# Attention gate on eight cores: mirrored blocks of own pairs from direct scores, turned by DMA as exponents

**Trace summary.** How to read it: one execution, slowest core, us unless ns; L and a number is a source line. 1 busy time by engine, 2 the same in 40 slices (tenths; PEclk the granted TensorE clock), 3 DMA queues, 4 the chain that set the end, 5 groups by cost and what they waited for, 6 DMA issues and landing times.

```text
span 429.2 us, 7008 instructions; the slowest of 8 cores (427.5 to 429.2 us)
## 1 busy us (share of the span) xinstructions
PE 402.4 (94%) x2210; PEld 201.1 (47%) x2210; DVE 359.8 (84%) x619; ACT 286.9 (67%) x619; POOL 137.5 (32%) x180
## 2 busy tenths in 40 slices
PE   5796999999999999999999999999999999999970
PEld 0132445444455454455454554555455455665540
DVE  3979667879889989999999999999787998448986
ACT  2767497787876868777877867756766876435500
POOL 3786322213122313132222213344344544232100
PEclk9988999999999999999999999999999999999995
DMA  7948322534444443444535344777897878745405
GB/s 211 236 81 137 73 50 49 89 60 74 75 73 75 74 75 67 81 75 73 97 54 98 69 79 75 123 124 126 260 165 124 143 129 139 121 73 98 76 0 195
DMA packets 37172, 43.97 MB, mean 102 GB/s; under 512 B 19408, under 2 KB 19472, under 8 KB 37136
## 3 DMA queue, kind: packets, MB, share of 16 engines
q0 software_dynamic: 16992, 30.94, 41.9%
q1 hardware_dynamic: 20144, 12.59, 12.0%
HBM read 6.42 MB, written 2.10 MB: 20 GB/s over the span
## 4 chain that ended last, share of the span: by engine, by line
PE 67%; DVE 13%; issue 7%; ACT 4%; DMA 3%; POOL 2%; SPq 2%; DVEq 0%; ACTq 0%; POOLq 0%
PE ps L1012 31%; PE ps L1046 29%; DVE cacc L799 4%; PE ps L1026 2%; DVE weight L819 2%; ACT e_ring L639 2%; DMA store<-xt 2%; DVE t_ring L779 2%; PE ps L1018 2%; POOL xTl L509 1%; DMA xl<-xTl 1%; DVE store L943 1%; DVE el_ring L787 1%; ACT eh_ring L634 1%; SPq L427 1%
## 5 line engine op out<-in xcount | busy, mean ns | idle before, releaser
L521 POOL DMA_DIRECT2D zsum<-e_ring x118 | 103.2, 899 | 245.0 <-ACT e_ring L639 212.2
L779 DVE SCALAR_TENSOR_TENSOR t_ring<-ps,shift 128x512 f32<-128x512 f32 x128 | 88.0, 688 | 42.5 <-PE ps L1012 32.1
L634 ACT ACTIVATE eh_ring<-t_ring 128x512 f16<-128x512 f32 x128 | 80.7, 631 | 44.9 <-DVE t_ring L779 32.5
L1012 PE MATMUL ps<-xh 128*128 128x512 f16 (+3 forms) x288 | 105.6, 368 | 5.3 <-DMA xl<-xTl 3.8
L614 ACT ACTIVATE store<-ps,nbias 128x512 f32<-128x512 f32 x128 | 86.7, 679 | 30.3 <-DVE weight L819 28.8
L1012 PE MATMUL ps<-xh,xl 128*128 128x512 f16 (+3 forms) x288 | 105.7, 368 | 0.0
L1012 PE MATMUL ps<-xl,xh 128*128 128x512 f16 (+3 forms) x288 | 105.7, 368 | 0.0
L1046 PE MATMUL ps<-eh_ring,xTl 128*128 128x512 f16 x256 | 97.3, 380 | 0.0
L1046 PE MATMUL ps<-eh_ring,xTh 128*128 128x512 f16 x256 | 97.3, 380 | 0.0
L1046 PE MATMUL ps<-el_ring,xTh 128*128 128x512 f16 x256 | 97.1, 379 | 0.0
L819 DVE SCALAR_TENSOR_TENSOR weight<-store,rz_row,weight 128x512 f32<-128x512 f32 x120 | 89.6, 747 | 0.8
(11 more groups left out here) (111 smaller groups left out, 286.0 us busy)
## 6 DMA issues: line engine op xcount, KB each, us to landing
zsum<-e_ring POOLq DMA_DIRECT2D x118, 256.0 KB, 3.3
store<-xt SPq DMA_DIRECT2D x8, 512.0 KB, 9.9
store<-xq SPq DMA_DIRECT2D x4, 512.0 KB, 9.7
out<-store SPq DMA_DIRECT2D x8, 256.0 KB, 3.0
xh<-xTh SPq DMA_TRANSPOSE x8, 3.2
xl<-xTl SPq DMA_TRANSPOSE x6, 3.1
w1T<-w1t SPq DMA_DIRECT2D x1, 64.0 KB, 12.0
w2T<-w2t SPq DMA_DIRECT2D x1, 64.0 KB, 11.5
```

The lines of the kernel that those rows point to most:

```text
L521: nc.gpsimd.dma_start(zsum[:, z_copy[v], cols(tile.blk)], e_ring[:, v % E_SLOTS, :], accum_op=ALU.add).then_inc(z_added[v % E_SLOTS], 16)
L634: nc.scalar.activation(eh_ring[:, v % RING, :], t_ring[:, v % EXPONENTS, :], ACT.Exp).then_inc(eh_done, 1)
L779: nc.vector.scalar_tensor_tensor(t_ring[:, tile.v % EXPONENTS, :], ps[:, tile.bank, :], float(2.0 ** (-2 * XS)), shift[:, cols(tile.blk)], ...
L1012: last = nc.tensor.matmul(wide(ps[:, slot, new:]), a[:, tile.row, k, :], channels(c, k, tile.blk * TPB + len(kept), TPB - len(kept)), star ...
```

**Starting point.**

- time, median of 3 runs: 431.86 us (431.35 to 432.05)
- the profiled execution: its time, and its span on the slowest core: 431.39 us, 429.2 us
- spans of the eight cores: 427.5 to 429.2 us
- PE, DVE, ACT, POOL busy: 402.4, 359.8, 286.9, 137.5 us
- `flipped`, L1026: transposes of 128x128 fp32: 96
- accumulating DMAs on `zsum`: 118 of 256 KB, 3.3 us from issue to landing

**Reference program.**

```python
def _L0_conv_ref(x, gamma, w1, b1, w2, b2):      # x (4, 256, 64, 64) f32
    mu = jnp.mean(x, axis=1, keepdims=True)
    var = jnp.var(x, axis=1, keepdims=True)
    x_norm = (x - mu) * jax.lax.rsqrt(var + EPS)
    x_flat = x_norm.reshape(B, C, H * W)
    correlation = jnp.einsum('bcn,bcm->bnm', x_flat, x_flat)   # symmetric
    attn = jax.nn.softmax(correlation, axis=-1)
    context = jnp.einsum('bcm,bnm->bcn', x_flat, attn).reshape(B, C, H, W)
    s = jnp.mean(context + x, axis=(2, 3))
    h = jax.nn.relu(s @ w1.T + b1)
    cw = jax.nn.sigmoid(h @ w2.T + b2)
    return x + gamma * (context * cw[:, :, None, None])
```

**Patch.** For each pair the direct scores are no longer copied and transposed. ScalarE takes from the same PSUM bank, after the two exponents of the direct tile, two more by row (fp16 into `fold_src`, fp32 into `fold_f32`), with the row's own bias and a row sum into `fold_z`; VectorE subtracts them for the low half; one DMA transpose for each tile (24 in all, 256 KB each) turns both halves into `fold_dst`, from which the mirrored context matmuls read. The mirrored tiles leave the list of tiles, so they need no bank, no `sub`, no two exponents of their own and no accumulating DMA; a step of this stage now has one score tile and two context tiles. The casts of `weight` move ahead. The sums of x over tokens go by a small DMA round trip over HBM and not by matmul. At the end the sums of the last block are gathered, inverted and spread one to two steps earlier (`rz_wide` in two buffers, three late tiles and not two), and the last context's first channel half is signalled apart. The cut diff (declarations of buffers and semaphores left out):

```diff
@@ -65,14 +65,19 @@
     own0 = None
     def add(kind, row, blk, t, pv=False, first=False, last=False, kept=(), taken=(), pair=None):
-        nonlocal v, o
+        nonlocal v, o, cx
         other = kind == "other"
+        if kind == "flip":
+            flips.append(Tile(None, kind, row, blk, t, None, cx, len(accs), first, last, None, (), (), pair, None, None))
+            cx += 1
+            return
         k = len(tiles)
         bank = k % RING if own0 is None else (k - own0) % (RING - 1)
-        tiles.append(Tile(k, kind, row, blk, t, v if pv else None, len(accs) if pv else None, first, last,
+        tiles.append(Tile(k, kind, row, blk, t, v if pv else None, cx if pv else None, len(accs) if pv else None, first, last,
                           o if other else None, kept, taken, pair, bank, holds.get(bank)))
         holds[bank] = tiles[-1]
         v += pv
+        cx += pv
         o += other
     columns = [b for i in range(QB) for b in (i, QB + i)]
...
@@ -96,23 +101,19 @@
         pairs += [(a + i, a + w + j) for a in range(0, QB, 2 * w) for i in range(w) for j in range(w)]
         w //= 2
-    for p in range(len(pairs) + 1):
-        if p < len(pairs):
-            i, j = pairs[p]
-            for t in range(TPB):
-                add("direct", i * TPB + t, j, t, True, t == 0, t == TPB - 1, pair=p)
-            accs.append(j)
-        if p >= 1:
-            i, j = pairs[p - 1]
-            for t in range(TPB):
-                add("flip", j * TPB + t, i, t, True, t == 0, t == TPB - 1, pair=p - 1)
-            accs.append(i)
+    for p, (i, j) in enumerate(pairs):
+        for t in range(TPB):
+            add("direct", i * TPB + t, j, t, True, t == 0, t == TPB - 1, pair=p)
+        accs.append(j)
+        for u in range(TPB):
+            add("flip", j * TPB + u, i, u, True, u == 0, u == TPB - 1, pair=p)
+        accs.append(i)
     own0 = len(tiles)
     for i in range(QB):
         for t in range(TPB):
             add("direct", i * TPB + t, i, t, True, t == 0, t == TPB - 1)
         accs.append(i)
-    return tiles, accs
+    return tiles, accs, flips, pairs
 def attention_gate_kernel(nc, xt, xq, gamma, w1t, b1, w2t, b2, out):
...
@@ -158,6 +164,16 @@
     sent = [v for v in z_copy if z_prior[v] is not None]
     blk_of = {tile.v: tile.blk for tile in by_v}
+    at_step = {}
+    for tile in by_v:
+        if tile.pair is None:
+            at_step.setdefault(tile.k + LAG, []).append(tile)
+        else:
+            at_step.setdefault(PAIR0 + (tile.pair + 1) * TPB + tile.t // 2, []).append(tile)
+    for tile in flips:
+        at_step.setdefault(PAIR0 + (tile.pair + 1) * TPB + (TPB + tile.t) // 2, []).append(tile)
+    assert [c.cx for k in sorted(at_step) for c in at_step[k]] == list(range(len(by_v) + len(flips)))
+
     def column(row):
         return place[row // TPB] * TPB + row % TPB
...
@@ -392,11 +431,17 @@
                 return zsum[:, z_copy[v], cols(blk_of[v])]
             return e_ring[:, v % E_SLOTS, :]
+        def used(v):
+
+            return pv_done, by_v[v].cx + 1
+
+        def folded(tile):
+
+            return tile.pair * TPB + tile.t
+
         def copies_by(tile):
-            if tile.pair is not None:
-                return len(keeping) + tile.pair * TPB + tile.t + 1
-            return len(keeping) + PAIRS * TPB + tile.blk * (TPB - 1) + min(tile.t + 1, TPB - 1)
+            return len(keeping) + tile.blk * (TPB - 1) + min(tile.t + 1, TPB - 1)
         def cols(blk):
             return slice(blk * BLK, (blk + 1) * BLK)
...
@@ -442,6 +487,21 @@
                 if i == 2:
                     shifts_across(2)
                     shifts_across(3)
+
+            wait_apart(sp, (xrow_done, 1))
+            sp.dma_start(row_dram.rearrange("(a t) c -> a t c", a=1), x_row[:]).then_inc(row_out, 16)
+            wait_apart(sp, (row_out, 16))
+            with nc.allow_non_contiguous_dma(reason="two kilobytes"):
+                for k in range(CH):
+                    sp.dma_start(x_part[:, k, :], row_dram[:, k * P:(k + 1) * P].rearrange("t p -> p t")).then_inc(row_in, 16)
+
+            for p in range(PAIRS):
+                for t in range(TPB):
+                    wait_apart(sp, (fold_low, p * TPB + t + 1))
+                    if p >= 2 and t == 0:
+                        wait_apart(sp, (pv_done, flips[(p - 1) * TPB - 1].cx + 1))
+                    sp.dma_start_transpose(fold_dst[:, p % 2, t].rearrange("p a u j -> p (a u) j"),
+                                           fold_src[:, t].rearrange("p a n -> p (a n)")).then_inc(fold_across[t], 16)
             wait_apart(sp, (w_done, OTHERS))
             for j in range(QB):
...
@@ -620,17 +680,38 @@
                 act.wait_ge(s_ready, tile.k + 1)
                 act.wait_ge(sub_done, tile.v + 1)
-                if tile.pair is not None:
-                    nc.scalar.copy(s_mem[:, tile.pair % 2, tile.t, :], ps[:, tile.bank, :]).then_inc(copy_done, 1)
-                elif tile.t < TPB - 1:
+                if tile.blk == 0 and tile.t == 0:
+                    act.wait_ge(fold_low, FOLDS)
+                if tile.blk == 1 and tile.t == 0:
+                    for t in range(TPB):
+                        act.wait_ge(fold_across[t], 16 * PAIRS)
+                if tile.t < TPB - 1:
                     later = slice((tile.t + 1) * P, BLK)
                     nc.scalar.copy(s_mem[:, tile.blk % 2, tile.t, later], ps[:, tile.bank, later]).then_inc(copy_done, 1)
+            def fold_exps(tile):
+
+                n = folded(tile)
+                act.wait_ge(s_ready, tile.k + 1)
+                act.wait_ge(sub_done, tile.v + 1)
+                if n == 0:
+                    act.wait_ge(fold_ready, 1)
+                if tile.pair:
+                    act.wait_ge(fold_across[tile.t], 16 * tile.pair)
+                i = pairs[tile.pair][0]
+                by, down = fold_bias[:, i, tile.t:tile.t + 1], float(2.0 ** (-2 * XS))
+                nc.scalar.activation(fold_src[:, tile.t, 0, :], ps[:, tile.bank, :], ACT.Exp, bias=by, scale=down)
+                if n >= 2:
+                    act.wait_ge(fold_low, n - 1)
+                nc.scalar.activation(fold_f32[:, n % 2, :], ps[:, tile.bank, :], ACT.Exp, bias=by, scale=down,
+                                     accum_out=fold_z[:, i, tile.t, turns[i].index(tile.pair):turns[i].index(tile.pair) + 1]
+                                     ).then_inc(fold_exp, 1)
+
             def exps(v):
                 act.wait_ge(sub_done, v + 1)
                 if v >= RING:
-                    act.wait_ge(pv_done, v - RING + 1)
+                    act.wait_ge(*used(v - RING))
                 nc.scalar.activation(eh_ring[:, v % RING, :], t_ring[:, v % EXPONENTS, :], ACT.Exp).then_inc(eh_done, 1)
                 if v >= E_SLOTS:
                     act.wait_ge(el_done, v - E_SLOTS + 1)
...
@@ -644,10 +725,12 @@
                 nc.scalar.copy(wh[:, cols(j)], weight[:, cols(j)]).then_inc(wh_cast, 1)
             for tile in tiles:
-                if tile.kind == "direct":
+                if tile.kind == "direct" and tile.pair is None:
                     keep_scores(tile)
                 if tile.v is not None:
                     exps(tile.v)
+                if tile.pair is not None:
+                    fold_exps(tile)
                 if tile.kind == "other":
                     row_exps(tile)
                     keep_rows(tile)
...
@@ -783,14 +866,31 @@
                 dve.wait_ge(e_done, v + 1)
                 if v >= RING:
-                    dve.wait_ge(pv_done, v - RING + 1)
+                    dve.wait_ge(*used(v - RING))
                 nc.vector.tensor_tensor(el_ring[:, v % RING, :], exponents(v), eh_ring[:, v % RING, :],
                                         ALU.subtract).then_inc(el_done, 1)
+            def fold_biases():
+
+                dve.wait_ge(wide_done, QB)
+                nc.vector.tensor_scalar(fold_bias, s_wide[:, :, :, 0], -1.0, None, ALU.mult).then_inc(fold_ready, 1)
+
+            def fold_low_part(tile):
+
+                n = folded(tile)
+                dve.wait_ge(fold_exp, n + 1)
+                nc.vector.tensor_tensor(fold_src[:, tile.t, 1, :], fold_f32[:, n % 2, :], fold_src[:, tile.t, 0, :],
+                                        ALU.subtract).then_inc(fold_low, 1)
+
+            def fold_sums(i):
+
+                dve.wait_ge(fold_exp, FOLDS)
+                nc.vector.tensor_reduce(fold_sum[:, i], fold_z[:, i, :, 0:len(turns[i])], AX.X, ALU.add).then_inc(fold_zs, 1)
+
             def add_context(tile):
                 n, bank = tile.acc, acc_bank(tile.acc)
-                dve.wait_ge(pv_done, tile.v + 1)
+                dve.wait_ge(pv_done, tile.cx + 1)
                 to = cacc[:, :, cols(tile.blk)]
                 if n < QB:
                     nc.vector.tensor_copy(to, ps[:, bank:bank + CH, :]).then_inc(acc_done, 1)
...
@@ -830,16 +930,23 @@
                 dve.wait_ge(zs_done, i + 1)
```

(161 more changed lines are left out.)

**After the run.** Faster: a run takes 1.5% less time than it did.

| | before | after |
|---|---|---|
| time, median | 431.96 us | 425.48 us (424.6 to 426.5) |
| ratio after to before, 95% interval | | 0.9853 (0.9824 to 0.9882) |
| profiled execution: slowest core, median of cores | 429.2, 428.2 us | 422.8, 421.5 us |
| PE, DVE, ACT, POOL busy, slowest core | 402.4, 359.8, 286.9, 137.5 us | 389.6, 345.3, 275.5, 115.6 us |
| from the start of the last row exponent to the first weight-column matmul, by core | 102.6 to 102.7 us | 93.8 to 96.1 us |

The kernel became 6.5 us faster, a little over half of the 11.6 us of the sum. The stretch of the table's last row holds 2.6 us more context work in the kernel after, since four mirrored tiles now stand behind the first weight columns and not two; the row above it holds as much less.

The account below looks back on a forecast made before the run. TensorE was taken to bound the stage of the own pairs. Gains of 10.3 + 0.8 + 2 us less 1.5 us gave 11.6 us, so 420.3 us, range 416.0 to 426.0 us.

Parts of the forecast that it names:

- the 11.6 us of the sum: Whole kernel: predicted gain, 10.3 + 0.8 + 2 - 1.5 us, to about 420.3 us, some 3% faster.
- The transposes of TensorE: Pair stage: removing 96 fp32 transposes saves their share of the chain of waits, 2.4% of 429.2 us, 10.3 us.
- The end: Kernel's end: spread sums and last normalisation come ahead of the last context, worth about 2 us.
- the token sums: Eight token-sum matmuls on TensorE go, giving about 0.8 us more.
- the start of the pair stage: First four steps: TensorE about 1.9 us each, VectorE about 2.8 us; first pair's mirrored exponents late, costing 1.5 us.
- VectorE's work in a step: Pair stage: near 3.4 us on VectorE in a step of 3.9 us, said to fit with little room.
- the landing of a transpose: Pair stage: a DMA transpose lands in 3.2 us, inside a step, and has nearly two steps.
- the way to a slower kernel: Pair stage: transposes land in 8 us or more, each pair stalls TensorE over 2 us, about 436 us; chance of slower 0.11.

**Why it is faster, and why by 6.5 us and not by 11.6.**

- **The transposes of TensorE are gone, as said.** The prediction took 10.3 us off the pair stage for 96 fp32 transposes, by their share of the chain of waits. It held. With the wait for the first pair's transposes taken out (its mirrored contexts read other data), six cores took 91.2 us over the stretch of the pair stage (from the last row exponent to the first weight-column matmul) beside 102.6 us before, with 1.3 us still lost to a wait and with 2.6 us of context work moved behind the stretch: 102.6 - (91.2 - 1.3) - 2.6 = 10.1 us. This is worked out by difference; no run took out the transposes alone.
- **The end, as said.** The prediction had 2 us for spreading the last sums ahead of the last context and 0.8 us for the token sums. Both alone on the kernel before took 429.09 us beside 432.01, 2.9 us. How the 2.9 us divide between the two was not tried.
- **The step that failed is the start of the pair stage, put at 1.5 us.** It cost 3.7 to 4.5 us of standing TensorE on every core, 4.4 us on the slowest, and about 1.6 us more by a lower clock on four of the eight. The 1.5 us was not worked out: the prediction's own figures, four steps of 2.8 us on VectorE against 1.9 us on TensorE, would put VectorE 3.6 us late. This stall is the main cause of the missing gain. On the slowest core 2.6 of its 4.4 us came from VectorE, late at the start of the stage, and 1.8 us from DMA transposes that landed late. With the weight additions on VectorE and the accumulating DMAs around the first pair both cut short, TensorE stood still for 0.04 us at most in 255-303 us, no clock fell there, and the kernel took 418.65 us and not 425.48, 6.8 us less (7.7 us by the ratios to the kernel before, since this ran on another chip, where that took 432.80 us and not 431.96). The mean span of the eight cores fell from 421.3 to 415.2 us, 6.1 us. Of that, by the traces, 4.1 us are the stall (the mean of the cores), 0.8 the clock (1.6 us on half of them) and 0.6 come from VectorE ahead of the stage; 0.6 us are not assigned. The slowest core gained more than the mean, from 423.7 to 416.7 us.
- **First mis-sized piece: VectorE came to the stage late.** The prediction weighed VectorE's work in a step against TensorE's and let it start on time. The trace shows its first `sub` at 263.08 us behind two weight additions. That was there in the kernel before as well (the first `sub` behind two weight additions at 262.21 us on the slowest core), and cost nothing, since nothing hung on the exponents so soon. With the additions cut short the wait for VectorE's low part, 1.3 us, was gone, and 1.8 to 3.0 us of standing were left; the time was 421.48 us. With the landing made short instead, the 1.3 us for the low part and 1.3 us for the transpose stayed, so by that run VectorE's lateness is 2.6 of the 4.4 us.
- **Second mis-sized piece: the landing of a transpose.** The prediction said that one lands in 3.2 us, by the older transposes, which run while the DMA engines have less to do. The first pair's last one took 4.3 to 5.1 us. A transpose and an accumulating DMA each need about 1.6 us of all sixteen engines, 3.2 us a step; the first steps are 2.5 us long, since VectorE is catching up, and the windows show a DMA share of 1.06 and 1.29. Later steps are 3.9 us long, the share in 287-351 us is 0.74 to 0.95 on the slowest core, and nothing waits. With the accumulating DMAs of twelve tiles cut to 8 of 512 columns the landing was 3.2 us, 1.8 us of the standing went, and the kernel took 421.62 us. The prediction named slow transposes only as the way to a slower kernel, at 8 us in every pair. Such landings did come, in the second pair (7.0 to 9.4 us for its first transpose), and cost nothing there; the wait was for the first pair's last one, at 5 us. That they cost nothing is partly luck: with the first pair's wait taken out, two of eight cores did stall at the second pair.
- **A term left out: the clock.** On cores 1, 4, 6 and 7 TensorE's granted clock fell to 0.50 (1.2 of 2.4 GHz) after it had stood still, and six matmuls went in 2 us and not eleven. The stretch was 95.6 to 96.1 us on them and 93.8 to 94.5 us on the others. With the accumulating DMAs cut short TensorE stood still for 2.6 us, at most 1.3 us at a time, and no core fell; with VectorE's additions cut short it stood 1.8 to 3.0 us in one wait, and four cores fell, so the sum of the standing time alone does not tell which core falls. The Trainium skill, "TensorE: Matmul & The Clock Gate", Part 1, says that the throttled clock is the default state and that activity releases it; the trace agrees, at 0.50 after the stall and 0.97 two microseconds later.
- **The pieces are not separate.** With VectorE alone relieved the transposes came closer together and landed in 4.8 to 6.0 us, so the DMA engines took back part of what VectorE gave. With only the first pair's wait for its transposes taken out, two of eight cores stalled at the second pair for a transpose of 7.7 to 8.0 us, and the time, that of the slowest core, was 421.03 us though six cores had lost only 1.3 us. That stall is only shown, not taken apart.
- **What stays open.** Why the DMAs get so slow at the second pair: with the accumulating DMAs cut short its first transpose still took 5.1 to 5.4 us, at a DMA share of 0.74 or less in 263-287 us, and with VectorE relieved as well 3.1 to 3.3 us. What the clock falls added to the kernel's time is not shown either: the slowest core of the one profiled execution after (core 0) shows no clock fall in the pair stage, but came to this stage later, with its last row exponent at 262.5 us beside 259.5 to 262.1 us on the others. Before, these were 259.2 to 261.6 us. With only the end order and the token sums changed they were 259.1 to 262.2 us, so this spread of some 3 us is not from the new pair stage; what makes it was not tried.

**What to carry to other kernels.**

Judge a new hand-over (exponent, low part, DMA transpose, matmul) at the first time that it is used, and not only by the steady step: start from where each engine really stands when the stage begins, read off the timeline, and add the load of the DMA engines at the pace at which the engines catch up, not at the steady pace. Where every core must arrive, price the clock too: some 4 us of standing TensorE cost 1.6 us more on the cores whose clock fell, and if one of these is the slowest core, the kernel's time takes it in full. And when two waits stand in a row, relieve each alone and then both: each cut alone brought about 4 us here and left 1.8 to 3.0 us of standing TensorE, both brought 6.8 us and left none.

**What the runs showed of the hardware that was not expected.**

- A DMA transpose of 256 KB within SBUF costs about as much of the sixteen engines as an accumulating DMA of 256 KB, 1.6 us each. The Trainium skill, "DMA: Bandwidth & Descriptors", section "Latency and other measured facts", has 261 GB/s as a DMA transpose's effective bandwidth with a non-contiguous middle dimension; an estimate by that page is 1.0 us for 256 KB (262,144 bytes). The queue's row in this case gives 1.6 us, 167 GB/s, beside other traffic, and the measurement decides here.
- The first pair's last transpose landed in 3.2 us with a DMA share of 0.5 to 0.7, and in 4.3 to 5.1 us at 1.0 to 1.4. The next pair's first took 7.0 to 9.4 us, and with only the first pair's wait taken out one took 7.95 us where the share had been 1.18 to 1.27 since 271 us. The share does not tell all: 5.1 to 5.4 us were measured at 0.74 or less too.
- The clock fell on four cores and not on the other four with nearly the same missing time (3.9 to 4.5 us beside 3.7 to 4.4 us), in one execution of one program.
